# Reordering accumulating DMAs and ScalarE squares inside the scan phase of a two-layer metaformer kernel

## The chip, the cores and the metric

The kernel runs on one core of a Trainium2 chip. The metric is the device time of one execution in microseconds; lower is better. All data are fp32.

## What is computed

The input `x` has the shape (64, 56, 56, 128). Two layers follow, each a mixing step and a second step, with a normalisation ahead of each and a residual around each. The parts in the middle are the ones that the change touches (shortened):

```python
# layer 0: windowed attention, then a recurrence over the 3136 tokens of each image
x = x + attention(ln(x))
yt = sigmoid(wx_t + yt @ V.T)              # one step for each token, all 64 images at once
t = t + ys
# layer 1: a gated complex state of 16 steps at each token, then an expert layer
inp = delta * input_gate * (B * x)          # complex product, B from a 7 x 7 DFT
for _ in range(16):
    h = forget_gate * (A * h) + inp         # A, h complex; h starts at zero
x = x + h
t = t + experts(ln(t))                      # top-8 tokens for each of 64 experts
```

The 16 steps are not run one by one. With constant gates and A the state is a polynomial, which the kernel builds by squaring: t0, t1, t2 and d0, d1, d2 are the squared traces and determinants of a 2 x 2 matrix, f0 and f1 are factors made from them.

## The kernel before

Three phases run one after the other, with a barrier between them: `attention_phase`, `scan_phase` and `expert_phase`. The change is in `scan_phase` alone.

`scan_phase` takes the tokens in chunks of TF = 128 (25 of them, the last with 64), and each chunk has NO = 4 slots of 16 images. In one slot (j, s) these run side by side:

- **The recurrence (layer 0)** of chunk j, K = 32 steps a slot. For each step TensorE multiplies the state by `vh` into PSUM `pW` (L1282), and ScalarE applies tanh and writes it to `XU` (L1156). One step waits for the one before on the other engine.
- **The first half of layer 1** for group oc of 16 images, of chunk j - 1. TensorE turns `XU` into `pY` (L1250), ScalarE writes half of it plus a half into `X2` (`residual`, L1118), GpSimd adds the stored x1 to it with an accumulating DMA (`add_x1`, L818), VectorE takes the statistics (L946 and `moments`), GpSimd computes the power and `nmr` (L858 to L862), ScalarE normalises into `XN` (L1172), which has the memory of f1. TensorE turns that (L1269) and multiplies by the gate weights (L1311), and ScalarE writes tanh and exp of the gates (L1126, L1128, L1135, L1216). VectorE forms the products with B into `BX` and `Dl` (L939, L940).
- **The second half** for the group before it, o = oc - 1: VectorE computes t, d, the inputs and the two outputs (L1021 to L1084) with squares by ScalarE (L1177 to L1207). GpSimd adds the two outputs to `X2` with accumulating DMAs: `add_state` (L825, in the same slot) and `add_input` (L833, in the next one), and SyncE stores the result.

A slot has one of two orders. With s = 0 the statistics stand behind the operation L1034 of VectorE, and `add_x1(oc)` is issued at the slot's beginning. With s > 0 the statistics come first, and `add_x1` was issued at the end of the slot before. With s = 2 VectorE and GpSimd also prepare the parameters of a chunk (`spectrum`, `bounded`, L848 to L851, L865 to L867).

Every engine goes through its list in order, and a wait holds everything behind it. ScalarE's list is a loop over k = 0 to 31: a step of the recurrence, then what the loop body puts at that k, in the order of its lines. Residuals of the next group stand at k = 18, 20, 22, 24 and TensorE's turns for them at k = 17, 19, 21, 23 (neither with s = 3); the gates stand at k = 17 and up. The loads of the recurrence's inputs (`XQ`) are issued by ScalarE in `keep_turned`, at k = 1, 4, 7, 10.

Semaphores that the change touches: `dv` counts VectorE's operations of the second half (24 a group), `am` counts ScalarE's squares (7 a group), `both_added` the landing of `add_input`, `first_added` that of `add_state`.

Of the kernel before, what the change touches and what calls it, by code (L numbers as in the profile page):

```python
# [15 lines left out]
ACT = mybir.ActivationFunctionType  # L16
# [36 lines left out]
def wait(eng, sem, value):  # L53

    if isinstance(value, int) and value <= 0:
        return
    eng.wait_ge(sem, value)
# [571 lines left out]
def scan_phase(nc, B, x1_d, xh_d, gram, w_ffnT, v_ffnT, gamma, beta, w_gates, b_gates, dft, kernA, kernB,  # L629
# [19 lines left out]
    NA = 7  # L649

    def size(j):
        return min(TF, S - j * TF)
# [14 lines left out]
    with ExitStack() as ctx:  # L667
# [81 lines left out]
        def slots():  # L749


            for j in range(-1, NCH + 2):
                for s in range(NO):
                    g = (j - 1) * NO + s
                    if g <= NGR:
                        yield (j, s, g if 0 <= g < NGR else None, g - 1 if 1 <= g else None,
                               0 <= j < NCH, j + 1 < NCH)
# [9 lines left out]
        def rows_of(dram, b0, n, j):  # L767
            return dram[j * TF:j * TF + size(j), b0:b0 + n, :].rearrange("t b c -> t (b c)")
# [29 lines left out]
        @block.gpsimd  # L798
        def _(pool):
            pool.memset(kern[:], 0.0).then_inc(ini, 1)  # L800
            pool.memset(nhalf[:], -0.5)
            pool.memset(epst[:], 1e-6)
            pool.memset(twentieth[:], 0.05)
            pool.memset(eps8[:], 1e-8)
            pool.memset(phalf[:], 0.5)
            pool.memset(cols[:, 0:1], 1.0)
            pool.memset(cols[:, 1:2], 0.5)
            pool.memset(cols[:, 2:3], -0.5).then_inc(pch, 1)
            pool.wait_ge(pch, 1)

            pool.wait_ge(dch, 5)
            pool.tensor_tensor(fld[4], fld[3], nhalf[:, 0:C], ALU.pow).then_inc(pch, 1)

            def add_x1(o):

                c, s_ = divmod(o, NO)
                pool.wait_ge(x2_d, o * NQ + NQ)
                pool.dma_start(X2[o % NX][0:size(c)].rearrange("t b c -> t (b c)"), rows_of(x1_d, OS * s_, OS, c),  # L818
                               accum_op=ALU.add).then_inc(x1_added[o % 2], 16)

            def add_state(o):

                n = size(o // NO)
                pool.wait_ge(dv, o * NV + NV - 2)
                pool.dma_start(X2[o % NX][0:n].rearrange("t b c -> t (b c)"), XN[0:n].rearrange("t b c -> t (b c)"),  # L825
                               accum_op=ALU.add).then_inc(first_added, 16)

            def add_input(o):

                n = size(o // NO)  # L830
                pool.wait_ge(dv, o * NV + NV)
                pool.wait_ge(first_added, (o + 1) * 16)
                pool.dma_start(X2[o % NX][0:n].rearrange("t b c -> t (b c)"),  # L833
                               Wv[0:n].rearrange("t r b c -> t (r b c)"),
                               accum_op=ALU.add).then_inc(both_added, 16)

            for j, s, oc, o, scan, prep in slots():
                if oc is not None and s == 0:
                    add_x1(oc)
                if o is not None and o >= 1:  # L840
                    add_input(o - 1)
                if scan and s == NO - 2:
                    tj = size(j)
                    pool.wait_ge(raw_d, j + 1)
                    wait(pool, bp, (j - 1) * NO)
                    pb = par_b[j % 2][0:tj]
                    rw = raw[0:tj]
                    pool.tensor_tensor(pb[:, 0:HC], rw[:, 2 * HC:3 * HC], twentieth[0:tj], ALU.mult)  # L848
                    pool.tensor_scalar(pb[:, HC:2 * HC], rw[:, 2 * HC:3 * HC], 0.05, None, ALU.mult)
                    pool.tensor_scalar(pb[:, 2 * HC:3 * HC], rw[:, 3 * HC:4 * HC], -0.05, None, ALU.mult)  # L850
                    pool.tensor_scalar(pb[:, 3 * HC:4 * HC], rw[:, 3 * HC:4 * HC], 0.05, None,  # L851
                                       ALU.mult).then_inc(pb_d, 1)
                if oc is not None:
                    tc = size(oc // NO)
                    r = rst[0:tc]
                    pool.wait_ge(ag_d, oc + 1)
                    wait(pool, xn_d, oc * NQ)
                    pool.tensor_tensor(r, var[0:tc], epst[0:tc], ALU.add).then_inc(ep_d, 1)  # L858
                    pool.wait_ge(ep_d, oc + 1)
                    pool.tensor_tensor(r, r, nhalf[0:tc, 0:OS], ALU.pow).then_inc(pw_d, 1)  # L860
                    pool.wait_ge(pw_d, oc + 1)
                    pool.tensor_tensor(nmr[0:tc], mean[0:tc], r, ALU.mult).then_inc(rs_d, 1)  # L862
                if scan and s == NO - 2:
                    pool.wait_ge(pr_d, j * 3 + 3)
                    pool.tensor_tensor(sa[0:tj], sa[0:tj], eps8[0:tj], ALU.add).then_inc(pm_d, 1)  # L865
                    pool.wait_ge(pm_d, j + 1)
                    pool.tensor_tensor(sa[0:tj], sa[0:tj], phalf[0:tj], ALU.pow).then_inc(mag_d, 1)  # L867
                if oc is not None:
                    tc = size(oc // NO)
                    pool.wait_ge(bp, oc + 1)  # L870
                    pool.dma_start(BX[0:tc].rearrange("t r b c -> t (r b c)"), Dl[0:tc].rearrange("t r b c -> t (r b c)"),
                                   accum_op=ALU.add).then_inc(bx_d, 16)
                if oc is not None and s + 1 < NO:
                    add_x1(oc + 1)
                if o is not None:
                    add_state(o)
            add_input(NGR - 1)

        @block.vector
        def _(dve):  # L880
# [9 lines left out]
            for i in range(2):  # L890
                o = 2 * HC * i + HC
# [32 lines left out]
            def did(w):  # L924
                w.then_inc(dv, 1)

            def flat(v):
                return v.rearrange("t r b c -> t (r b c)")
# [62 lines left out]
            for j, s, oc, o, scan, prep in slots():  # L991
# [6 lines left out]
                if o is not None:  # L998
# [4 lines left out]
                    d0, t1, d1, t2, d2 = (half[n][0:tm] for n in ("d0", "t1", "d1", "t2", "d2"))  # L1003
# [5 lines left out]
                    def after(n):  # L1009
                        dve.wait_ge(dv, o * NV + n)  # L1010
# [26 lines left out]
                if o is not None:  # L1037
                    after(7)
                    wait(dve, both_added, o * 16)
                    turned_by(tm, Wv, inp, a, wp_d)  # L1040
                    dve.wait_ge(wp_d, o + 1)
                    dve.tensor_tensor(flat(wv), flat(wv), flat(dl), ALU.add).then_inc(wv_d, 1)
                    dve.wait_ge(am, o * NA + 1)
                    did(dve.scalar_tensor_tensor(t1, d0, -2.0, t1, ALU.mult, ALU.subtract))
                    dve.wait_ge(wv_d, o + 1)
                    did(dve.scalar_tensor_tensor(flat(wv), flat(tf), 1.0, flat(wv), ALU.add, ALU.mult))  # L1046
# [41 lines left out]
        def _(act):  # L1088
# [51 lines left out]
            for j, s, oc, o, scan, prep in slots():  # L1140
                conv = oc is not None
                tc = size(oc // NO) if conv else 0
                if o is not None:
                    tm = size(o // NO)
                    d0, t1, d1, t2, d2 = (half[n][0:tm] for n in ("d0", "t1", "d1", "t2", "d2"))
# [3 lines left out]
                def needs(n):  # L1149
                    act.wait_ge(dv, o * NV + n)  # L1150

                for k in range(K):
# [11 lines left out]
                    if conv and 10 <= k < 10 + NQ:  # L1164
# [7 lines left out]
                            w = act.activation(XN[0:tc, i, :], X2[oc % NX][0:tc, i, :], ACT.Identity,  # L1172
                                               bias=nmr[0:tc, i:i + 1], scale=rst[0:tc, i:i + 1])
                        w.then_inc(xn_d, 1)
                    if o is not None and k == 9:
                        needs(4)
                        act.activation(t1, t0, ACT.Square).then_inc(am, 1)  # L1177
                        act.activation(f0[:, 0], t0, ACT.Square, bias=cols[0:tm, 1:2]).then_inc(am, 1)
                    if o is not None and k == 14:
                        act.activation(d1, d0, ACT.Square).then_inc(am, 1)  # L1180
                    if o is not None and k == 15:
                        act.wait_ge(am, o * NA + 3)
                        act.activation(d2, d1, ACT.Square).then_inc(am, 1)
                    if scan and s == NO - 2 and k == 25:
# [11 lines left out]
                    if o is not None and k == 16:  # L1196
                        needs(8)
                        act.activation(t2, t1, ACT.Square).then_inc(am, 1)
                    if o is not None and k == 19:
                        if conv:  # L1200
                            act.wait_ge(bp, oc + 1)
                        wait(act, first_added, o * 16)
                        act.activation(f1[:, 0], t1, ACT.Square, bias=cols[0:tm, 2:3]).then_inc(am, 1)
                    if o is not None and k == 21:
                        needs(11)
                        act.wait_ge(am, o * NA + 6)
                        act.activation(t1, t2, ACT.Square, bias=cols[0:tm, 2:3]).then_inc(am, 1)  # L1207
# [597 lines left out]
```

## Time and profile before

| | us |
|---|---|
| median of 3 runs | 12853.28 |
| lowest and highest | 12846.67 and 12854.65 |
| the profiled execution's own time | 12854.65 |
| its span, first to last instruction | 12852.8 |

| engine | busy us | share of the span |
|---|---|---|
| TensorE, matmul | 9377.5 | 73% |
| TensorE, weight load (beside the matmul) | 6938.5 | 54% |
| VectorE | 10198.6 | 79% |
| ScalarE | 9137.3 | 71% |
| GpSimd | 5260.0 | 41% |

The shares are means over three phases. The mean granted clock of TensorE was 0.804 of full speed. In the rows, PE is TensorE's matmul, PEld its weight load, DVE VectorE, ACT ScalarE, POOL GpSimd and SP SyncE; L12 is line 12 of the kernel; `s_f` stands for f0, f1 and `XN` alike, `s_t` for t1 and t2, `s_d` for d0, d1 and d2, `s_X` for `X2`, and the "q" behind an engine is its queue of DMA issues. Numbers of a timeline row are start and length in us, and in brackets the idle time ahead of it with what ended it.

### The profile page before, as it was taken

How to read it: one execution, taken by the hardware profiler on the slowest of the kernel's cores; microseconds unless marked ns; L12 is line 12 of the kernel's file. 1: busy time of each engine (PE TensorE's matmuls, PEld its weight loads, DVE VectorE, ACT ScalarE, POOL GpSimd, SP SyncE). 2: the span in 40 equal slices, each digit the busy share in tenths (PEclk: the TensorE clock that was granted, in tenths of full speed). 3: DMA queues.
4: the chain of work that ended last, by engine and by line, in shares of the span. 5: the costliest groups of instructions: out<-in, count | busy, mean ns of one | idle time of the engine just before them, and what ended most of it. 6: DMA issues, size and time to landing. Idle time of an engine off the chain costs nothing. (4 is left out here: it accounts for less than half of the span.)

```text
span 12852.8 us, 223254 instructions
## 1 busy us (share of the span) xinstructions
PE 9377.5 (73%) x77110; PEld 6938.5 (54%) x77110; DVE 10198.6 (79%) x22621; ACT 9137.3 (71%) x21851; POOL 5260.0 (41%) x4855
## 2 busy tenths in 40 slices
PE   7888888888888888676767766767767675255554
PEld 5666666666666667454444544545444443133243
DVE  6777777777777777189999999999999999899900
ACT  6888888888888888377777777777777776477610
POOL 4444444444444444123232232222322222288866
PEclk9999999999999999666767767666667676677755
DMA  3333333333333333145455455455554554566544
GB/s 73 82 82 82 82 82 82 82 82 82 82 82 82 82 82 72 52 98 115 106 113 113 110 112 112 110 113 110 111 113 107 112 112 92 82 131 122 97 82 69
DMA packets 1451133, 1215.62 MB, mean 95 GB/s; under 512 B 65493, under 2 KB 1337368, under 8 KB 1399844
## 3 DMA queue, kind: packets, MB, share of 16 engines
q1 hardware_dynamic: 1290212, 653.81, 22.1%
q0 software_dynamic: 103232, 444.75, 18.9%
q10 hardware_dynamic: 56576, 102.79, 2.3%
q8 instruction: 630, 10.32, 0.3%
q14 instruction: 483, 3.96, 0.1%
HBM read 567.56 MB, written 325.32 MB: 69 GB/s over the span
## 5 line engine op out<-in xcount | busy, mean ns | idle before, releaser
L1282 PEld LDWEIGHTS s_pW<-s_XU,s_vh 128*128 128x128 f32 x6272 | 1434.0, 261 | 1694.8 <-ACT s_XU L1156 1427.4
L1282 PE MATMUL s_pW<-s_XU,s_vh 128*128 128x64 f32 x6272 | 1509.7, 334 | 802.3 <-ACT s_XU L1156 802.3
L1156 ACT ACTIVATE s_XU<-s_pW 128x64 f32<-128x64 f32 x3136 | 732.6, 234 | 1250.0 <-PE s_pW L1282 1230.8
L1311 PE MATMUL s_pG<-s_wg,s_XNT 128*128 128x384 f32 (+1 forms) x3200 | 1498.7, 556 | 10.7 <-ACT s_Z L1128 10.7
L414 ACT ACTIVATE KB<-pV,qkb 32x392 f32<-32x392 f32 x2048 | 1188.2, 580 | 25.7 <-PE pV L504 1.9
L254 POOL TENSOR_TENSOR SS<-SS,mx 128x784 f32<-128x784 f32 x512 | 768.8, 1502 | 798.6 <-DVE mx L347 798.4
L1172 ACT ACTIVATE s_f<-s_X,s_nmr,s_rst 128x128 f32<-128x128 f32 (+1 forms) x1600 | 653.8, 484 | 399.6 <-POOL s_nmr L862 399.6
L262 POOL TENSOR_TENSOR XR<-XR,pbias 112x512 f32<-112x512 f32 x448 | 570.4, 1273 | 672.3 <-DMA XR<-in_x_dram 672.3
L466 ACT ACTIVATE XH<-XR,nm,rs 112x128 f32<-112x128 f32 x1792 | 731.3, 482 | 112.0 <-POOL nm L273 103.6
L512 PE MATMUL pS<-KB,QT 128*64 128x196 f32 x8192 | 793.7, 336 | 0.0
L358 DVE RECIPROCAL rc<-pO 128x16 f32<-128x16 f32 x512 | 131.4, 257 | 805.5 <-PE pO L555 805.5
L1269 PE MATMUL s_pN<-s_ident,s_f 128*128 128x128 f32 (+1 forms) x800 | 210.1, 416 | 725.5 <-ACT s_f L1172 335.5
L534 PE MATMUL pV<-wq,XT 128*49 128x64 f32 x16384 | 566.6, 222 | 236.9 <-ACT KB L414 236.2
L512 PEld LDWEIGHTS pS<-KB,QT 128*64 128x64 f32 x8192 | 545.1, 137 | 352.3 <-issue 285.8
L555 PE MATMUL pO<-Vb,PT 128*64 128x66 f32 x16384 | 593.5, 226 | 167.7 <-DVE gram L352 163.9
L534 PEld LDWEIGHTS pV<-wq,XT 128*49 128x49 f32 x16384 | 490.4, 124 | 357.9 <-ACT KB L414 357.1
L555 PEld LDWEIGHTS pO<-Vb,PT 128*64 128x64 f32 x16384 | 523.7, 138 | 256.7 <-DVE gram L352 217.4
L1242 PE MATMUL s_pW<-s_XU,s_ws 128*128 128x512 f32 x784 | 653.4, 928 | 1.2 <-ACT s_XU L1107 1.2
L1126 ACT ACTIVATE s_TG<-s_pG 128x256 f32<-128x256 f32 (+1 forms) x1600 | 639.3, 400 | 13.6 <-DVE s_Wv L1046 3.7
L437 ACT COPY Vb<-pV 49x512 f32<-49x512 f32 x1024 | 597.8, 584 | 63.2 <-PE pV L534 4.9
L1311 PEld LDWEIGHTS s_pG<-s_wg,s_XNT 128*128 128x128 f32 (+1 forms) x3200 | 563.1, 213 | 144.3 <-issue 102.5
L1678 PE MATMUL e_pT<-e_ident,e_X 112*128 112x112 f32 x1792 | 307.8, 336 | 427.1 <-ACT e_X L1614 269.6
(261 smaller groups left out, 28667.5 us busy)
## 6 DMA issues: line engine op xcount, KB each, us to landing
XL<-in_x_dram SPq DMA_DIRECT2D x64, 1568.0 KB, 12.6
XR<-in_x_dram SPq DMA_DIRECT2D x64, 1568.0 KB, 18.4
x_dram<-XR SPq DMA_DIRECT2D x64, 1568.0 KB, 8.0
xh_dram<-XH SPq DMA_DIRECT2D x64, 1568.0 KB, 8.1
e_X<-out_dram SPq DMA_DIRECT2D x64, 1568.0 KB, 15.7
s_XQ<-xh_dram ACTq DMA_DIRECT2D x384, 256.0 KB, 4.6
s_X<-x_dram POOLq DMA_DIRECT2D x96, 1024.0 KB, 8.0
s_BX<-s_Dl POOLq DMA_DIRECT2D x96, 1024.0 KB, 7.0
```

The source lines that it names most:

```text
L254: pool.tensor_tensor(sv[:], sv[:], mx[wi % 2][:].unsqueeze(2).broadcast_to([P, 16, L]), ALU.subtract).then_inc(s_sub, 1)
L414: i = act.activation(KB[par][r, :, h, :], pV[r, 0:NW * L].rearrange("c (w l) -> c w l", l=L), ACT.Identity, bias=qkb[r, 1:2])
L466: i = act.activation(XH[q.par][:, n0, 0:C], XR[q.par][:, n0, :], ACT.Identity, bias=nm2[:, k, t:t + 1], scale=rs2[:, k, t:t + 1])
L512: i = pe.matmul(pS[64 * s:64 * s + 64, p // 2, (p % 2) * NH * L:(p % 2 + 1) * NH * L], QT[par][:, w * L:w * L + 64], KB[par][:, w, :, :].r ...
L534: i = pe.matmul(pV[64 * o:64 * o + L, 64 * w:64 * w + 64], XT[im.par][:, wi, w, :], wq[:, 2 * C:3 * C].rearrange("c (a b d) -> c a b d", a ...
L555: i = pe.matmul(pO[64 * s:64 * s + 64, hp, 66 * p:66 * p + 66], PT[par][:, p, hp, 64 * s:64 * s + 64], Vb[par][:, w, hp, :], start=True, s ...
L1126: act.activation(TG[0:tc, :, i, :], bank[:, 0:2 * C].rearrange("t (r c) -> t r c", r=4), ACT.Tanh, scale=0.5)
L1156: act.activation(XU[j % 2][:, t, :], pW[t // R % 2][:, B * (t % R):B * (t % R) + B], ACT.Tanh, scale=0.5).then_inc(u_sb, 1)
L1172: w = act.activation(XN[0:tc, i, :], X2[oc % NX][0:tc, i, :], ACT.Identity, bias=nmr[0:tc, i:i + 1], scale=rst[0:tc, i:i + 1])
L1242: pe.matmul(pW[r % 2][:, 0:R * B], ws[:], XU[j % 2][:, R * r:R * r + R, :].rearrange("c t b -> c (t b)"), start=True, stop=False, skip_gro ...
L1282: pe.matmul(pW[t // R % 2][:, B * (t % R):B * (t % R) + B], vh[:], before, start=False, stop=True, skip_group_check=True).then_inc(z_ps, 1)
L1311: pe.matmul(pG[i % 3][0:tc, 0:3 * C], XNT[:, i, 0:tc], wg[:], start=True, stop=True).then_inc(g_ps, 1)
```

## The change

Four edits, all in `scan_phase`:

1. GpSimd: with s = 0, `add_input(o - 1)` is issued ahead of `add_x1(oc)` instead of behind it. In the other slots the order stays as it is, as no `add_x1` stands there.
2. VectorE: the operation on t1 (L1044) waits for three squares of ScalarE instead of one.
3. ScalarE: t1 and f0 are squared at k = 6 instead of 9, and d1 at k = 8 instead of 14; d2 stays nearly where it was (k = 14 for 15).
4. ScalarE: f1 is squared at k = 20 instead of 19, and t1 (second time) at k = 22 instead of 21.

```diff
             for j, s, oc, o, scan, prep in slots():
+                if o is not None and o >= 1:
+                    add_input(o - 1)
                 if oc is not None and s == 0:
                     add_x1(oc)
-                if o is not None and o >= 1:
-                    add_input(o - 1)
...
-                    dve.wait_ge(am, o * NA + 1)
+                    dve.wait_ge(am, o * NA + 3)
                     did(dve.scalar_tensor_tensor(t1, d0, -2.0, t1, ALU.mult, ALU.subtract))
...
-                    if o is not None and k == 9:
+                    if o is not None and k == 6:
                         needs(4)
                         act.activation(t1, t0, ACT.Square).then_inc(am, 1)
                         act.activation(f0[:, 0], t0, ACT.Square, bias=cols[0:tm, 1:2]).then_inc(am, 1)
+                    if o is not None and k == 8:
+                        act.activation(d1, d0, ACT.Square).then_inc(am, 1)
                     if o is not None and k == 14:
-                        act.activation(d1, d0, ACT.Square).then_inc(am, 1)
-                    if o is not None and k == 15:
                         act.wait_ge(am, o * NA + 3)
                         act.activation(d2, d1, ACT.Square).then_inc(am, 1)
...
-                    if o is not None and k == 19:
+                    if o is not None and k == 20:
                         if conv:
                             act.wait_ge(bp, oc + 1)
                         wait(act, first_added, o * 16)
                         act.activation(f1[:, 0], t1, ACT.Square, bias=cols[0:tm, 2:3]).then_inc(am, 1)
-                    if o is not None and k == 21:
+                    if o is not None and k == 22:
                         needs(11)
                         act.wait_ge(am, o * NA + 6)
                         act.activation(t1, t2, ACT.Square, bias=cols[0:tm, 2:3]).then_inc(am, 1)
```

## Rows read from the trace of the kernel before

**Rows 1.** Windows view: busy us of each engine, TensorE's clock, DMA share, GB/s.

```profile
core 0: us, PE busy (x) PEld busy (x) DVE busy (x) ACT busy (x) POOL busy (x), PEclk, DMA share, GB/s
7000.00:7200.00 200.00, 138.33 (x524) 98.74 (x523) 185.94 (x177) 142.12 (x358) 57.37 (x32) 0.67 0.49 110
```

**Rows 2.** Waits of VectorE from 5700 to 10500 us: total us, times, longest.

```profile
DVE s_st L946 <- DMA s_X<-x_dram: 104.8, 21, 6.1
DVE s_t L1066 <- ACT s_t L1207: 89.0, 60, 1.5
DVE s_f L1064 <- ACT s_f L1203: 39.3, 54, 1.1
...
DVE s_Wv L939 <- DMA s_X<-s_Wv: 36.4, 23, 2.7
```

**Rows 3.** Waits of ScalarE, the same stretch.

```profile
ACT s_f L1172 <- POOL s_nmr L862: 330.7, 46, 12.0
```

**Rows 4.** Timeline of VectorE: a slot with s = 0, and one chunk's end.

```profile
7274.70 2.36 DVE L1082 SCALAR_TENSOR_TENSOR s_Wv<-s_f,s_IN 128x1024 f32<-128x1024 f32 x2
...
7293.20 3.19 DVE L946 BATCH_NORM_STATS2 s_st<-s_X 128x6 f32<-128x128 f32 x16 [4.56 <-DMA s_X<-x_dram]
...
7298.95 2.29 DVE L939 TENSOR_TENSOR s_Wv<-s_IN,s_par_a 128x2048 f32<-128x2048 f32 x1 [1.64 <-DMA s_X<-s_Wv]
...
7321.89 1.23 DVE L1066 SCALAR_TENSOR_TENSOR s_t<-s_t,s_d 128x1024 f32<-128x1024 f32 x1 [1.50 <-ACT s_t L1207]
...
7502.95 2.36 DVE L1082 SCALAR_TENSOR_TENSOR s_Wv<-s_f,s_IN 128x1024 f32<-128x1024 f32 x2
```

**Rows 5.** Timeline of GpSimd: its queue around the same slot.

```profile
7227.96 0.86 POOL L833 DMA_DIRECT2D s_X<-s_Wv  x1 [7.11 <-DMA s_X<-s_f]
...
7274.97 0.86 POOL L825 DMA_DIRECT2D s_X<-s_f  x1 [18.62 <-DVE s_f L1078]
7285.23 0.87 POOL L818 DMA_DIRECT2D s_X<-x_dram  x1 [9.40 <-ACT s_X L1118]
7285.76 1.22 POOL L833 DMA_DIRECT2D s_X<-s_Wv  x1
...
7300.69 0.63 POOL L862 TENSOR_TENSOR s_nmr<-s_mean,s_rst 128x16 f32<-128x16 f32 x1
```

**Rows 6.** The slot's DMAs: KB and us to landing; engines' share; the store's (7299 to 7306).

```profile
s_X<-s_Wv POOLq DMA_DIRECT2D x1, 1024.0 KB, 13.1
...
7289.00:7291.00 2.00, 1.69 (x9) 1.69 (x9) 0.00 (x0) 1.22 (x4) 0.00 (x0) 0.50 1.05 217
...
q1 hardware_dynamic: 2064, 1.05, 52.7%
```

**Rows 7.** Timeline of ScalarE in the slot with s = 1, k = 14 to 21.

```profile
7362.65 1.05 ACT L1180 ACTIVATE s_d<-s_d 128x1024 f32<-128x1024 f32 x1
...
7372.07 1.15 ACT L1203 ACTIVATE s_f<-s_t,s_cols 128x1024 f32<-128x1024 f32 x1
...
7373.52 0.24 ACT L1156 ACTIVATE s_XU<-s_pW 128x64 f32<-128x64 f32 x1
7373.64 0.70 ACT L1118 ACTIVATE s_X<-s_pY,s_cols 128x512 f32<-128x512 f32 x1
...
7374.73 1.21 ACT L1207 ACTIVATE s_t<-s_t,s_cols 128x1024 f32<-128x1024 f32 x1
...
7378.83 0.22 ACT L1156 ACTIVATE s_XU<-s_pW 128x64 f32<-128x64 f32 x1 [0.77 <-PE s_pW L1282]
```

**Rows 8.** Timeline of TensorE in the same slot: a step, four transposes.

```profile
7373.01 0.33 PE L1282 MATMUL s_pW<-s_XU,s_vh 128*128 128x64 f32 x2
...
7374.40 0.86 PE L1250 MATMUL s_pY<-s_ident,s_XU 128*128 128x128 f32 x4
```

**Rows 9.** Timeline of VectorE in the slot with s = 3: its fourth operation.

```profile
7460.72 1.21 DVE L1026 SCALAR_TENSOR_TENSOR s_d<-s_TG,s_d 128x1024 f32<-128x1024 f32 x1
```

**Rows 10.** Timeline of ScalarE in that slot: k = 6 and k = 10.

```profile
7459.29 0.22 ACT L1156 ACTIVATE s_XU<-s_pW 128x64 f32<-128x64 f32 x1 [0.78 <-PE s_pW L1282]
...
7466.47 0.22 ACT L1156 ACTIVATE s_XU<-s_pW 128x64 f32<-128x64 f32 x1 [1.71 <-PE s_pW L1282]
```

## The prediction

> **What bounds the kernel now.** I read the page for the phases first. The change touches only the scan phase, which runs from about 5300 to 11000 us. The window view there [rows 1] shows VectorE busy 186 us of 200, ScalarE 142, TensorE 138 and GpSimd 57, with TensorE's granted clock at 0.67 and the DMA engines half used. So VectorE is nearest to full, and what can move the time is its idle time and who ends it. That is the waits view [rows 2]. Over 4800 us, 84 slots, VectorE idles 104.8 us for the landing of x1 (`add_x1`), 36.4 us for the landing of `add_input`, and 39.3 and 89.0 us for two squares of ScalarE. These are the waits that the diff touches. ScalarE for its part stands 330.7 us before the normalisation, waiting for GpSimd's `nmr` [rows 3].
>
> The timeline says in which slots. A chunk of four slots takes 228.25 us (from the L1082 at 7274.70 to that at 7502.95 [rows 4]). The x1 wait (4.56 us at L946) and the `add_input` wait (1.64 us at L939) both stand in the slot with s = 0: 21 to 23 times in 84 slots [rows 2], so once a chunk. I call the slots s0 to s3.
>
> **The chain of s0.** ScalarE writes the fourth residual, GpSimd issues x1 at 7285.23 and 0.53 us later the input [rows 5]. x1 lands just before the statistics start, at 7293.20. They release `nmr` (done 7301.3), ScalarE normalises and works on to the two squares, and the last one frees L1066 at 7321.89 after 1.50 us of idling [rows 4, 5]. From L1066 to the end of the slot VectorE has no wait. So s0 is set by the landing of x1, not by VectorE's own work, and whatever delays x1 or the last square delays the chunk.
>
> **The change, part by part.**
>
> *The order on GpSimd's queue.* The queue stands at `add_x1` until ScalarE's residual (7285.23), although the state's DMA has landed earlier: in the slot before, `add_input` was issued 7.11 us after the 0.86 us issue of the state, and here that gives 7274.97 + 0.86 + 7.11 = 7282.94 [rows 5]. So the input starts about 2.8 us earlier. x1 still starts at 7285.23, as its residual is not earlier, but now the input is ahead of it. What is second pays: the two, issued 0.53 us apart, took 8.0 us (7285.23 to 7293.20) and 13.1 us [rows 6], so the second landed at 7285.76 + 13.1 = 7298.9, which is 5.7 us after the first. While both were under way the DMA engines were fully busy (a share of 1.05 [rows 6]), so this is a sum of work, not an accident of order. With the first starting 2.3 us earlier (7282.94 against 7285.23) the second should land at about 7296.6, and now the second is x1: it was 7293.2, so +3.4 us. The bounds are 0 (both served side by side, x1 as before) and +3.4 + 3.7 = +7.1 us (below). I take 3.4. The 1.64 us wait for the input goes away, but the statistics' wait grows from 4.6 to 8.0 us, and `nmr`, the normalisation, and the two squares all come 3.4 us later. The removed 1.64 us lies beside that chain and is worth nothing while the chain ends last.
>
> What is released earlier also counts: the store of the result waits for `add_input`, so it is now issued near 7290.9 (8 us after 7282.94) and runs on the same engines while x1 does. It is worth 52.7% of a 7 us window, 3.7 us of all engines [rows 6]. In the kernel before it runs behind both. The store's packets are 0.5 KB (2064 for 1.05 MB) and the input's and x1's are 8 KB, so I expect the small ones to give way and put this at nothing, with 3.7 us as the bound.
>
> The Trainium skill (DMA: Bandwidth & Descriptors, Queues, rings and completion order) says that each DMA engine goes round its queues a whole packet of descriptors at a time. By that rule x1 could lose time to the store even though it comes from another queue, up to the 3.7 us that makes the bound; nothing in this trace has the two together.
>
> *d1 squared from k = 14 to k = 8.* It takes 1.05 us and stands in a stretch in which ScalarE has no gap (the normalisation up to k = 16) [rows 7], which everything later waits for. Ahead of k = 10 ScalarE has to wait anyway, for `nmr` in s0 and s2 (46 times in 84 slots [rows 3]) and for TensorE, which waits for a load of inputs, in s1 and s3 (1.71 us [rows 10]). So the work after is 1.05 us shorter in every slot. t1 and f0's squares go from k = 9 to k = 6 and are hidden by the same waits. The wait on four operations of VectorE, `needs(4)`, is now reached sooner: L1026 ends in s3 at 7461.93, 2.5 us behind the start of ScalarE's step k = 6 of that slot, 7459.29 [rows 9, 10]. Queued behind it are the scan's own steps. With that hold and two more squares the normalisation of s3 starts about 1.0 us later, which eats the 1.05 us there: s3 is left at zero. In s1 the hold is 1 to 2 us and fits into the input load's wait. The stronger wait on VectorE (am 3 for 1 at L1044) costs nothing: d1 squared is done by k = 9, and L1044 has six operations of 2.3 us between it and L1026; it is late next only if k = 8 slips past the normalisation.
>
> *f1 from k = 19 to 20, t1 from 21 to 22.* Even steps from 18 to 24 hold a residual of 0.70 us, odd ones the four transposes of TensorE. I walked s1. The step from k = 19 is filled by f1's square (1.15 us from 7372.07, and k = 20 starts at 7373.52); without it TensorE's product for k = 20 still ends at 7373.34, so k = 20 starts only 0.17 us sooner [rows 7, 8]. f1's square then stands behind the residual and ends at about 7375.2 for 7373.22, +2.0 us. That makes k = 20 long, but TensorE turns its next four transposes in that time (at 7374.40, just behind the residual's end at 7374.34, whatever stands behind it), so k = 21 closes up again: k = 22 starts as before. t1's square ends at 7378.1 for 7375.94, +2.2 us, and k = 24 starts 0.3 us later than 7378.83. With the 1.05 us from d1: f1 ends 0.9 us later, t1 1.1 us later, and ScalarE ends its slot 0.7 us earlier. The other bound is that nothing closes up: two squares on full steps cost 2.1 us, less 1.05 us, so ScalarE +1.05 and t1 +2.1.
>
> **The sum, per chunk.** s0: 3.4 (x1) + 1.1 (t1's square frees L1066 later) + 0.2 (ScalarE leaves s3 a little later) = +4.7. s1: here ScalarE's own chain sets the pace, it starts and ends 0.7 us earlier: -0.7. s2: `nmr` is set by VectorE's end of the slot before and GpSimd's queue, so only t1 counts: +1.1. s3: VectorE has no wait in it, and I put t1's square, 1.0 us later there, just inside the slack: 0. Together +5.1 us; with 24 such chunks +122 us. On the profiled execution's 12854.65 us (its span is 12852.8, and the median of the runs is 12853.28, so 1.4 us below it) that gives about 12976 us.
>
> **The rivals.**
>
> - *x1 is not pushed back* or its delay is partly hidden. Then s0 costs 1.3 and the chunk +1.7: about 12895 us. The same comes out if VectorE's own order sets s0: +3.4 - 1.64 = +1.8 us a chunk. For it: landing times of one execution; against it: the full DMA engines.
> - *The store takes its share of the engines from x1.* 3.7 us more a chunk: about 13065 us. The packets speak against it, the skill's rule for it.
> - *The squares are not absorbed.* s0 +5.7, s1 +1.05, s2 +2.1, so 8.9 us: about 13067 us. Against it: TensorE's transposes wait for the residual alone [rows 8].
> - *Faster, VectorE is the bound.* If `nmr` and the squares have slack behind VectorE in s0, the only thing that counts is the 1.64 us wait that goes away, once a chunk: -39 us, about 12815 us. It decides once x1 loses less than 1.6 us and the squares are not waited for. For it: VectorE's 93%; against it: the 1.5 us wait at L1066 stands at the end of the chain in 60 of 84 slots, and ScalarE is held 7.2 us on average by `nmr` in 46 [rows 2, 3].
>
> **How the numbers follow.** A difference under 0.2% (26 us) can't be told from none. I give the forecast 0.52, x1 not pushed back 0.20 (of which 0.06 ends within 0.2%), the store 0.08, the unabsorbed squares 0.06, the faster case 0.10, and 0.04 for several small parts that cancel. So slower is 0.52 + 0.14 + 0.08 + 0.06 = 0.80, the same 0.10, faster 0.10. The range is 12870 to 13070 us: from just under the smaller case to the two larger ones. The forecast's own is 12920 to 13040.
>
> **What would show it.** In the profile after: `add_input` of s0 issued about 8 us behind the state, and ahead of x1; its VectorE wait (36.4 us) gone; the wait of L946 for x1 up from about 5 to about 8 us, 21 times in the same stretch; ScalarE's 330.7 us before the normalisation up by 60 or more; L1064 and L1066 waiting about 1.1 us more together in s0 and s2, and no longer in s1; a chunk of 233 us instead of 228. The prediction is wrong if x1's landing takes 8 us from its issue as before (first part), if ScalarE's step k = 21 doesn't shrink to 0.8 us (third part), or if the hold at k = 6 in s3 delays ScalarE by more than the 1.05 us it gets back, which would show as a later x1 issue in s0.

## The result and the profile after

The changed kernel took 13168.36 us (median of 4, 13163.92 to 13181.59), the kernel before 12849.98 us (median of 4) on the same chip. The ratio is 1.0251, 95% interval 1.0233 to 1.0269: 2.5% slower, about 318 us. The forecast had the sign and less than half of the size (12976 us), and its range ended at 13070 us.

The waits of VectorE in the same 4800 us (total us, times, longest), of the changed kernel:

```profile
DVE s_st L946 <- DMA s_X<-x_dram: 176.0, 19, 10.4
DVE s_f L1064 <- ACT s_f L1203: 154.8, 58, 4.2
DVE s_BX L939 <- ACT s_f L1172: 135.3, 40, 5.1
DVE s_t L1066 <- ACT s_t L1207: 103.2, 61, 1.7
DVE s_Wv L939 <- DMA s_X<-s_Wv: 1.4, 1, 1.4
```

and one line of the kernel before that [rows 2] leaves out, the wait for the normalised tile:

```profile
DVE s_BX L939 <- ACT s_f L1172: 38.3, 23, 4.0
```

The wait for the input [rows 2] has gone, as it should, and three others have each grown by more than its 36.4 us: for x1 (from 104.8), for the normalised tile (from 38.3), and for f1's square (from 39.3). The timeline of VectorE says how they follow each other in a slot with s = 0:

```profile
7356.07 2.36 DVE L1082 SCALAR_TENSOR_TENSOR s_Wv<-s_f,s_IN 128x1024 f32<-128x1024 f32 x2
...
7379.23 3.19 DVE L946 BATCH_NORM_STATS2 s_st<-s_X 128x6 f32<-128x128 f32 x16 [9.22 <-DMA s_X<-x_dram]
...
7383.25 2.28 DVE L939 TENSOR_TENSOR s_Wv<-s_IN,s_par_a 128x2048 f32<-128x2048 f32 x1
7385.45 2.31 DVE L940 TENSOR_TENSOR s_Dl<-s_IN,s_par_a 128x2048 f32<-128x2048 f32 x1
7387.79 2.29 DVE L1042 TENSOR_TENSOR s_Wv<-s_Wv,s_Dl 128x2048 f32<-128x2048 f32 x1
...
7398.53 2.29 DVE L939 TENSOR_TENSOR s_BX<-s_f,s_par_b 128x2048 f32<-128x2048 f32 x1 [5.08 <-ACT s_f L1172]
...
7411.07 1.22 DVE L1064 SCALAR_TENSOR_TENSOR s_f<-s_f,s_d 128x1024 f32<-128x1024 f32 x1 [3.50 <-ACT s_f L1203]
7414.01 1.23 DVE L1066 SCALAR_TENSOR_TENSOR s_t<-s_t,s_d 128x1024 f32<-128x1024 f32 x1 [1.72 <-ACT s_t L1207]
...
7597.84 2.36 DVE L1082 SCALAR_TENSOR_TENSOR s_Wv<-s_f,s_IN 128x1024 f32<-128x1024 f32 x2
```

A chunk lasts 241.8 us (7597.84 - 7356.07) against 228.25 [rows 4]: 13.5 us more, and 24 of them are 324 us, about the 318 us lost. GpSimd's queue in the same slot:

```profile
7356.34 0.86 POOL L825 DMA_DIRECT2D s_X<-s_f  x1 [18.61 <-DVE s_f L1078]
7364.99 0.86 POOL L833 DMA_DIRECT2D s_X<-s_Wv  x1 [7.79 <-DMA s_X<-s_f]
7365.52 1.22 POOL L818 DMA_DIRECT2D s_X<-x_dram  x1
7383.42 2.19 POOL L858 TENSOR_TENSOR s_rst<-s_var,s_epst 128x16 f32<-128x16 f32 x1 [16.67 <-DVE s_var L85]
7385.69 4.86 POOL L860 TENSOR_TENSOR s_rst<-s_rst,s_nhalf 128x16 f32<-128x16 f32 x1
7390.63 0.67 POOL L862 TENSOR_TENSOR s_nmr<-s_mean,s_rst 128x16 f32<-128x16 f32 x1
```

and the same three operations of the kernel before, where VectorE stood still from 7297.3 to 7298.95 waiting for the input:

```profile
7297.39 0.21 POOL L858 TENSOR_TENSOR s_rst<-s_var,s_epst 128x16 f32<-128x16 f32 x1 [10.41 <-DVE s_var L85]
7297.68 2.93 POOL L860 TENSOR_TENSOR s_rst<-s_rst,s_nhalf 128x16 f32<-128x16 f32 x1
```

Counted from the slot's start (the end of L1082: 7277.06 and 7358.43), x1 is there at 16.1 and now at 20.8 us (+4.7), `nmr` at 24.3 and now at 32.9 us (+8.6), L1066 starts at 44.8 and now at 55.6 us (+10.8). So three things of 4.7, 3.9 and 2.1 us make up this slot. The second, the time from x1 to `nmr`, stood in no part of the forecast: GpSimd's addition takes 2.19 us instead of 0.21 and the power 4.86 instead of 2.93.

The lengths of the four slots in us, medians of 20 chunks in the middle of the phase, of this and of the experiments below (each column has its own median, so a row need not add up):

| kernel | s0 | s1 | s2 | s3 | chunk |
|---|---|---|---|---|---|
| before | 61.59 | 53.99 | 58.41 | 54.55 | 228.5 |
| changed | 71.99 | 54.36 | 61.06 | 54.46 | 241.9 |
| queue order alone | 69.18 | 53.55 | 58.23 | 54.54 | 235.5 |
| all squares, not the queue | 62.47 | 54.15 | 61.01 | 54.45 | 232.1 |
| changed, VectorE held | 67.40 | 54.33 | 60.88 | 54.46 | 237.1 |
| f1, t1 at k = 18 and 19 | 59.05 | 52.01 | 56.07 | 54.47 | 221.6 |

### The profile page after: what moved, and what is told of

Its sections match the earlier page's. It is cut to its first block and busy times, and to the rows that moved or that the text cites. A ratio compares the mean times of both kernels' runs of the same rounds, so it can differ in the third digit from the quotient of the medians.

```text
span 13156.4 us, 223254 instructions
## 1 busy us (share of the span) xinstructions
PE 9385.1 (71%) x77110; PEld 6941.7 (53%) x77110; DVE 10185.1 (77%) x22621; ACT 9159.4 (70%) x21851; POOL 5332.7 (41%) x4855
## 5 line engine op out<-in xcount | busy, mean ns | idle before, releaser
L825 POOL DMA_DIRECT2D s_X<-s_f x100 | 85.7, 857 | 1346.2 <-DVE s_f L1078 1332.9
```

## The experiments

### The parts of the change, one by one

Queue order alone (edit 1):

> Only the order on GpSimd's queue with s = 0. A chunk has a slot with s = 0, 24 of them. Theory (queue and GpSimd's three operations): x1 lands 4 us later, and rst, pow and nmr take 4 us longer, as VectorE no longer stands idle beside them: 8 us a chunk, about +190 us. Rival (x1's landing alone, as in the prediction): 3.4 to 4.2 us a chunk, +80 to +100 us.

```diff
+                if o is not None and o >= 1:
+                    add_input(o - 1)
                 if oc is not None and s == 0:
                     add_x1(oc)
-                if o is not None and o >= 1:
-                    add_input(o - 1)
```

Measured: 13016.48 us, ratio 1.0143 (1.0126 to 1.016) to a before of 12835.35: +181 us. The rival, x1's landing alone, is out. In its trace `rst`, `pow` and `nmr` have the lengths of the changed kernel:

```profile
7329.92 2.19 POOL L858 TENSOR_TENSOR s_rst<-s_var,s_epst 128x16 f32<-128x16 f32 x1 [16.36 <-DVE s_var L85]
7332.19 4.87 POOL L860 TENSOR_TENSOR s_rst<-s_rst,s_nhalf 128x16 f32<-128x16 f32 x1
```

All squares and the stronger wait, without the queue (edits 2 to 4):

> All moves of squares and the wait for am 3, the queue order as before. Theory (the late squares cost 2.3 to 2.7 us with s = 0 and s = 2 and 0.4 us with s = 1, d1's earlier square gives nothing): 5 us a chunk, about +125 us. Rival (the prediction's sizes, +1.3, -0.7, +1.1): +40 us. nmr should take as long as before in both.

```diff
-                    if o is not None and k == 19:
+                    if o is not None and k == 20:
...
-                    if o is not None and k == 21:
+                    if o is not None and k == 22:
```

(with the edits of the next but one run). Measured: 12943.23 us, ratio 1.0087 (1.007 to 1.0104): +108 us, near the theory. `nmr` keeps its time: the power takes 2.93 us in s0. The two parts give 181 + 108 = 289 us of the 318; their intervals reach about 22 us to either side, so an extra of the combination isn't shown.

Only the two late squares (the diff just above):

> Only f1's square at k = 20 and t1's at k = 22. Theory (d1's move gives nothing): the same as with all squares moved, +115 to +135 us. Rival (d1's move is worth 1.05 us with s = 0, 1 and 2): 50 to 75 us slower than with all squares moved.

Measured: 12935.95 us, ratio 1.0079 (1.0062 to 1.0096): +101 us, the same as with all squares moved, not 50 to 75 us more. So the early squares, d1's among them, gave nothing on top.

Only the early squares (edits 2 and 3):

> Only the squares of t1, f0 and d1 earlier, d2 at k = 14, and the wait for am 3. Theory (what follows is paced by TensorE at k = 16 and 17): within 0.2% of before. Rival (1.05 us saved with s = 0, 1 and 2): -50 to -75 us.

```diff
-                    dve.wait_ge(am, o * NA + 1)
+                    dve.wait_ge(am, o * NA + 3)
...
-                    if o is not None and k == 9:
+                    if o is not None and k == 6:
...
+                    if o is not None and k == 8:
+                        act.activation(d1, d0, ACT.Square).then_inc(am, 1)
                     if o is not None and k == 14:
-                        act.activation(d1, d0, ACT.Square).then_inc(am, 1)
-                    if o is not None and k == 15:
```

Measured: 12842.64 us, ratio 1.0007 (0.9997 to 1.0017): no difference. ScalarE and TensorE of the changed kernel at k = 16 and 17, the same slot with s = 0, show where the 1.05 us went. The first row is the end of the normalisation:

```profile
7396.86 1.64 ACT L1172 ACTIVATE s_f<-s_X,s_nmr,s_rst 128x128 f32<-128x128 f32 x4
...
7401.66 0.22 ACT L1156 ACTIVATE s_XU<-s_pW 128x64 f32<-128x64 f32 x1 [0.20 <-PE s_pW L1282]
7401.78 1.05 ACT L1198 ACTIVATE s_t<-s_t 128x1024 f32<-128x1024 f32 x1
7403.36 0.22 ACT L1156 ACTIVATE s_XU<-s_pW 128x64 f32<-128x64 f32 x1 [0.54 <-PE s_pW L1282]
```

```profile
7401.41 1.59 PE L1311 MATMUL s_pG<-s_wg,s_XNT 128*128 128x384 f32 x2
7402.80 0.53 PE L1282 MATMUL s_pW<-s_XU,s_vh 128*128 128x64 f32 x2
```

and the same of the kernel before, ScalarE first:

```profile
7306.88 1.65 ACT L1172 ACTIVATE s_f<-s_X,s_nmr,s_rst 128x128 f32<-128x128 f32 x4
...
7313.39 0.25 ACT L1156 ACTIVATE s_XU<-s_pW 128x64 f32<-128x64 f32 x1
```

```profile
7311.44 1.59 PE L1311 MATMUL s_pG<-s_wg,s_XNT 128*128 128x384 f32 x2
7312.83 0.53 PE L1282 MATMUL s_pW<-s_XU,s_vh 128*128 128x64 f32 x2
```

In the changed kernel ScalarE comes to k = 17 early and waits 0.54 us, 0.20 us more at k = 16. The step's product stands on TensorE behind the first gate product, which takes 1.59 us here at a granted clock of 0.50, that is 1.2 GHz. In the kernel before that product ended at 7313.36, and ScalarE began k = 17 at 7313.39 without a gap, as d1's square had filled it. From the end of the normalisation to k = 17 it is 4.86 us in both (7308.53 to 7313.39, 7398.50 to 7403.36).

### GpSimd beside VectorE

The changed kernel, with VectorE held after the statistics of s = 0 until `nmr` is done:

> The changed kernel, and with s = 0 VectorE stands still after the statistics until GpSimd has finished nmr. Theory (VectorE's large operations slow GpSimd's three small ones beside them, 2.2, 4.9 and 0.7 us): they shrink to about 0.2, 2.9 and 0.6 us or less, nmr comes 4 us earlier after the statistics although VectorE idles more, and the kernel is about 90 us faster than the changed one, near 13075 us. Rival (their length has another cause): nmr as late as in the changed kernel and VectorE's hold on top, no gain or slower than 13168 us.

```diff
                     after(7)
                     wait(dve, both_added, o * 16)
+                    if conv and s == 0:
+                        dve.wait_ge(rs_d, oc + 1)
                     turned_by(tm, Wv, inp, a, wp_d)
```

Measured: 13060.17 us, ratio 1.017 (1.0153 to 1.0187), 108 us below the changed kernel, near the 90 us of the theory. GpSimd's queue and VectorE's next operation (its row has the hold in brackets):

```profile
7364.34 0.21 POOL L858 TENSOR_TENSOR s_rst<-s_var,s_epst 128x16 f32<-128x16 f32 x1 [15.53 <-DVE s_var L85]
7364.63 2.93 POOL L860 TENSOR_TENSOR s_rst<-s_rst,s_nhalf 128x16 f32<-128x16 f32 x1
7367.64 0.22 POOL L862 TENSOR_TENSOR s_nmr<-s_mean,s_rst 128x16 f32<-128x16 f32 x1
```

```profile
7367.99 2.29 DVE L939 TENSOR_TENSOR s_Wv<-s_IN,s_par_a 128x2048 f32<-128x2048 f32 x1 [3.74 <-POOL s_nmr L862]
```

So a wait of 3.74 us was put in and 4.6 us a slot came out (71.99 to 67.40). The operations are back at 0.21 and 2.93 us, with nothing changed but VectorE's idleness. In the changed kernel the addition ends at 7385.61, 0.08 us after VectorE's L939 does (7385.53), and the power runs through L940 to 7387.76 and then takes 2.8 us more: GpSimd waits for whole operations of VectorE. The Trainium skill (SBUF — State Buffer, SBUF: two separate sides) states that a VectorE operation with two inputs in SBUF and a GpSimd operation that reads SBUF exclude each other, and that the one that starts first keeps the other out for its whole instruction. For GpSimd as the one that waits the traces agree, with 2.19 against 0.21 us. For VectorE they don't: in the kernel before, L939 starts at 7298.95, in the middle of the power (7297.68 to 7300.61), and takes 2.29 us [rows 4], the same as in the row above, where GpSimd has finished.

The same hold in the kernel before:

> The kernel before with the same hold. Theory: VectorE idles 1.6 us there anyway, beside GpSimd, so nmr gains 1 us at most, and VectorE's own work ends later: between 12 us faster and 30 us slower than before. Rival (nmr gains as in the changed kernel): 60 us and more faster.

```diff
+                    if conv and s == 0:
+                        dve.wait_ge(rs_d, oc + 1)
```

Measured: 12814.54 us, ratio 0.998 (0.9971 to 0.999): 26 us faster, beyond the 12 us allowed and far from 60. `nmr` ends 0.5 us earlier, as expected; s0 is 0.45 us shorter and s1 2.0 us shorter (52.02 us). The second neither theory has. VectorE's waits say where it comes from (the edit adds two lines, so L1064 and L1066 are L1066 and L1068 here, and L1203 and L1207 are L1205 and L1209):

```profile
DVE s_t L1068 <- ACT s_t L1209: 46.2, 36, 1.5
DVE s_f L1066 <- ACT s_f L1205: 18.8, 25, 1.6
```

They were 89.0 us in 60 waits and 39.3 in 54 [rows 2]. With s = 1 VectorE waits for t1's square in 7 of the 20 chunks instead of 17, and a slot of s1 without that wait lasts 52.0 us (once 52.9), one with it about 54. That VectorE, held in s0, comes to the squares later relative to ScalarE would explain it, but no run tests that.

### What delays x1

The changed kernel, with the store beside x1 held until x1 has landed:

> The changed kernel, with the store that would run beside x1 with s = 0 held until x1 has landed. Theory (x1 waits for the input's bytes, and the store's small packets give way): x1 lands 0.5 us earlier, 12 us in all. Rival (the store takes its 3.7 us from x1): x1 lands 3 to 4 us earlier, 70 to 90 us faster than the changed kernel.

```diff
                     sp.wait_ge(both_added, (o + 1) * 16)
+                    if (o + 2) % NO == 0 and o + 2 < NGR:
+                        sp.wait_ge(x1_added[o % 2], ((o + 2) // 2 + 1) * 16)
```

Measured: 13162.47 us, ratio 1.0248 (1.0231 to 1.0265): no difference to 1.0251. The DMA view of the slot, us to landing, first of the changed kernel, then of this one:

```profile
s_X<-x_dram POOLq DMA_DIRECT2D x1, 1024.0 KB, 13.7
out_dram<-s_X SPq DMA_DIRECT2D x1, 1024.0 KB, 9.5
```

```profile
s_X<-x_dram POOLq DMA_DIRECT2D x1, 1024.0 KB, 13.5
out_dram<-s_X SPq DMA_DIRECT2D x1, 1024.0 KB, 5.0
```

Beside x1 the store takes 9.5 us instead of 5.0 and x1 hardly notices (0.2 us). The packets of 0.5 KB give way. The Trainium skill (DMA: Bandwidth & Descriptors, Queues, rings and completion order) states that a DMA engine goes round its queues by whole packets of descriptors; the prediction allowed x1 a loss of up to 3.7 us by that rule, and it is 0.2 us here.

The queue order alone, with half of the input's bytes with s = 0; the kernel leaves out the other half of that addition:

> The queue order alone (13016 us), but with s = 0 the input's DMA adds only half of the columns; the other half of that addition is left out, so this part of the output lacks it. Theory (x1 waits for the bytes ahead of it): x1 lands 2.8 us earlier than with the whole input, and the kernel is about 65 us faster than the queue order alone, near 12950 us. Rival (x1's lateness comes from having another DMA ahead of it at all, whatever its size): x1 lands within 0.5 us of where it did, no gain.

```diff
+                w = OS * C // 2 if (o + 2) % NO == 0 else OS * C
-                pool.dma_start(X2[o % NX][0:n].rearrange("t b c -> t (b c)"),
-                               Wv[0:n].rearrange("t r b c -> t (r b c)"),
+                pool.dma_start(X2[o % NX][0:n].rearrange("t b c -> t (b c)")[:, 0:w],
+                               Wv[0:n].rearrange("t r b c -> t (r b c)")[:, 0:w],
```

Measured: x1 lands 18.2 us into the slot instead of 20.9, 2.7 us earlier, as the bytes say. The time is 12976.08 us, ratio 1.0104 (1.0087 to 1.0121): against its own before that is 134 us slower, for the 181 us of the queue order alone, so 47 us came back and not 65. In s0 1.6 us of the 2.7 came back (median); why not all stays open. x1's delay is a matter of the bytes ahead of it.

### Squares earlier instead of later

The kernel before, with the two squares moved the other way where ScalarE waits for TensorE:

> The kernel before, with f1's square at k = 18 and t1's at k = 19 in the slots with s < 3, where ScalarE waits for TensorE. Theory (what the squares' place costs is how late VectorE gets them, while TensorE sets the steps): the waits at L1064 and L1066 go away with s = 0 and s = 2, 2.5 us each, 100 to 120 us faster than before. Rival (ScalarE's own length sets the pace): no gain or slower, as the steps 18 and 19 get longer.

```diff
-                    if o is not None and k == 19:
+                    if o is not None and k == (18 if conv and s + 1 < NO else 19):
...
-                    if o is not None and k == 21:
+                    if o is not None and k == (19 if conv and s + 1 < NO else 21):
```

Measured: 12698.2 us, ratio 0.9889 (0.9873 to 0.9906): 143 us faster than before, more than the 100 to 120 expected. ScalarE at k = 18 and 19 of a slot with s = 0, and VectorE's two operations that wait for the squares:

```profile
7252.59 1.21 ACT L1203 ACTIVATE s_f<-s_t,s_cols 128x1024 f32<-128x1024 f32 x1
7254.06 0.26 ACT L1156 ACTIVATE s_XU<-s_pW 128x64 f32<-128x64 f32 x1
7254.18 1.18 ACT L1207 ACTIVATE s_t<-s_t,s_cols 128x1024 f32<-128x1024 f32 x1
```

```profile
7254.17 1.22 DVE L1064 SCALAR_TENSOR_TENSOR s_f<-s_f,s_d 128x1024 f32<-128x1024 f32 x1
7255.39 1.23 DVE L1066 SCALAR_TENSOR_TENSOR s_t<-s_t,s_d 128x1024 f32<-128x1024 f32 x1
```

Both run without a wait; over the 4800 us L1066 waits 4.5 us in all and L1064 none, for 89.0 and 39.3 us before. This beats both kernels, and shows that the lateness of the squares cost time in the kernel before too.

The last one has both gains:

> The squares at k = 18 and 19 (12698 us) and VectorE's hold with s = 0 together. Theory: once the squares are early, VectorE has no wait between the normalised tile and its end, so the hold makes VectorE 2 us later and nothing takes it back: about 1.9 us a chunk with s = 0, some 45 us slower than with the squares alone, near 12745 us. Rival (the two gains add, as nmr comes 0.5 us earlier): 25 us faster, near 12672 us.

Its edit is that of the squares at k = 18 and 19 with that of the hold. Measured: 12714.01 us, ratio 0.9901 (0.9885 to 0.9918), beside 0.9889 (0.9873 to 0.9906) without the hold. The intervals overlap, so whether the hold costs a little or nothing stays open. Both ideas missed: the theory's 12745 us would be a ratio of 0.992, the rival's 12672 us one of 0.987, and the interval leaves out both. The gains don't add, and the hold doesn't cost its full 2 us a chunk.

## Why the prediction was wrong

**The queue, x1: right in mechanism, a little small.** The input went first, x1 behind it, the 36.4 us wait went away and its 1.64 us were worth nothing to the time. x1 landed 4.2 us later (median) for 3.4 us, although it was issued 1 us earlier than before. It landed 6.3 us behind the input (median), where the forecast took the 5.7 us of the kernel before; the store is not the reason, as it is 6.3 us with the store held too, and the reason stays open.

**The queue, what the removed wait did: the step that failed most.** The prediction put at nothing what VectorE would do in the window that came free. I wrote that the removed 1.64 us "lies beside that chain and is worth nothing while the chain ends last". But GpSimd's three operations stand in that chain, and the addition and the power ran at their short lengths only because VectorE stood still when they started. With VectorE's Wv products starting right behind the statistics, `nmr` came 3.9 us later still: 94 us over 24 chunks. The rows that I had copied for `nmr` held the clue. [rows 5] has 0.63 us for L862 in s0, where the mean over the stretch is 1.44 us in the view by lines; I didn't ask why this slot's GpSimd was quick. The hold shows it.

**d1's square: failed.** "The work after is 1.05 us shorter in every slot" took ScalarE's lack of gaps at k = 10 to 16 for proof that ScalarE sets the pace. TensorE was just as late, its gate product first. The early squares alone changed nothing. The time from the normalisation to k = 17 stayed at 4.86 us. That makes the 1.05 us that I took off f1 and t1 in three slots wrong.

**f1's and t1's squares: sized right, but for d1.** I had +2.0 and +2.2 us for their ends before the relief. In s0 f1's square now ends 12.6 us after the normalisation, for 10.5 (+2.1), t1's 15.6 for 13.2 (+2.4), medians of the 20 chunks. The steps closed up again as said: k = 21 lasts 0.78 us.

```profile
7411.33 0.25 ACT L1156 ACTIVATE s_XU<-s_pW 128x64 f32<-128x64 f32 x1
...
7412.11 0.22 ACT L1156 ACTIVATE s_XU<-s_pW 128x64 f32<-128x64 f32 x1
```

So the rival of squares not absorbed is out as a mechanism; without the relief the sum came near its size all the same. In s2 the cost was 2.65 us for 1.1, half a us more than the missing relief explains: there the step k = 18 lasts 2.5 us for 2.1, and that stays open. s1 gave +0.4 for -0.7, and VectorE still waits there for t1's square, in all 20 chunks, where the forecast had that wait gone; s3 is unchanged, as forecast. (The hold on L1026 in s3 is 2.6 us by its own rows, 7461.93 less 7459.29, and not 2.5, which moves nothing.)

The forecast of 5.1 us a chunk was 4.7 - 0.7 + 1.1 + 0; measured is 10.4 + 0.4 + 2.65 - 0.1 = 13.35. The gap of 8.2 us is 3.9 us from GpSimd's operations, 0.8 us from x1, and 3.5 us from the squares, of which three times 1.05 is d1's relief. The rival of the store was out by its own run, and that of VectorE as the bound by the queue order's 181 us.

## What to carry to other kernels

A short wait may be what lets another engine through: before you count a removed wait as free or as a gain, look at what the other engines do in just that window, and compare their lengths there with those of the same operations elsewhere. An engine without gaps isn't the one that sets the pace if another would be ready no sooner; to find out, ask when the next thing that it waits for would have come. Work that another engine waits for belongs into the earliest step in which its own engine is idle, and here that was one step earlier for f1's square and two for t1's, not one later.

## What the runs showed of the hardware

GpSimd's addition of 128 x 16 elements took 0.21 us with VectorE idle and 2.19 us with a two-input operation of 128 x 2048 on VectorE; the power took 2.93 and 4.86 us. VectorE's operation took 2.29 us beside the power and without it. Of two 1 MB DMAs issued 0.53 us apart on GpSimd's queue the second lands later (x1 took 13.7 us behind the input and 8.0 us ahead of it), and halving the bytes of the first brings the second 2.7 us forward. Beside them a store of small packets from another queue takes nearly twice its time (5.0 to 9.5 us) and costs x1 0.2 us.
